# Message gathers and the last expert layer's row transfers with 128 lanes instead of 125

## What was changed

The message gathers, the row gathers and the result scatters of the expert layer move 128 lanes, where three of them carry nothing that is used; TensorE and VectorE still compute on 125. The tiles and indices get 128 partitions for it. The slot tables of the expert layer are computed for 128 lanes, the three extra ones naming token 0 to read and no token to write. The index area `ends` is cleared in partitions 96 to 128 at the start. The code also fills spare lanes of the edge blocks (four loads from ScalarE, row numbers from GpSimd), but the scatters of the edge rows themselves still take lanes 0 to 124.

```diff
-        sorted_rows = [dram(f"sorted{c}", CG[c] * GA * BR, RW) for c in range(len(CB))]
+        sorted_rows = [dram(f"sorted{c}", CG[c] * GA * BR + (128 - P) * EB * CB[c], RW) for c in range(len(CB))]
...
-        ends_kept = dram("ends_kept", P, 3 * ET)
+        ends_kept = dram("ends_kept", 128, 3 * ET)
...
-        xh = sb("xh", [P, 2, GT, D])
+        xh_all = sb("xh", [128, 2, GT, D])
+        xh = xh_all[0:P, :, :, :]
         xTg = area("xTg", [128, 2, 2, N])
-        yb = sb("yb", [P, 2, GT, D])
-        wk_area = sb("wk", [P, 2 * GT * D])
-        wk = wk_area[:, :].rearrange("p (s t d) -> p s t d", s=2, t=GT)
+        yb_all = sb("yb", [128, 2, GT, D])
+        yb = yb_all[0:P, :, :, :]
+        wk_area = sb("wk", [128, 2 * GT * D])
+        wk = wk_area[0:P, :].rearrange("p (s t d) -> p s t d", s=2, t=GT)
         ends = area("ends", [128, 2 * 8 * N])
         KEPT = 3 * ET
-        src_f, dst_f = ends[0:P, 0:ET], ends[0:P, ET:2 * ET]
+        src_all, src_f, dst_f = ends[:, 0:ET], ends[0:P, 0:ET], ends[0:P, ET:2 * ET]
         not_dst = ends[0:P, 2 * ET:KEPT]
         aT = ends[0:DE, KEPT:KEPT + 2 * N].rearrange("p (s n) -> p s n", s=2)
-        idx_a = sb("idx_a", [P, 2, EB], u32)
-        idx_b = sb("idx_b", [P, 2, EB], u32)
+        idx_all = [sb("idx_a", [128, 2, EB], u32), sb("idx_b", [128, 2, EB], u32)]
+        idx_a, idx_b = (i[0:P, :, :] for i in idx_all)
...
-        pos = big[0:P, 12000:12000 + ET]
+        pos_all = big[:, 12000:12000 + ET]
+        pos = pos_all[0:P, :]
+        spare_rows = x_area[:, 0:ET].bitcast(i32)
...
-        to_row = [idx_a[:, 0, :], idx_a[:, 1, :], idx_b[:, 0, :], idx_b[:, 1, :]]
+        to_row = [idx_all[k // 2][:, k % 2, :] for k in range(NV)]
...
-        mg4 = mid[0:P, 0:4 * HW * D].rearrange("p (s t d) -> p s t d", s=4, t=HW)
+        mg4_all = mid[:, 0:4 * HW * D].rearrange("p (s t d) -> p s t d", s=4, t=HW)
+        mg4 = mg4_all[0:P, :, :, :]
...
-        idx4 = idx_a[:, :, :].rearrange("p s (j k) -> p (s j) k", j=2)
+        idx4 = idx_all[0][:, :, :].rearrange("p s (j k) -> p (s j) k", j=2)
...
-        from_idx = idx_a[:, :, 0:ST]
-        out_idx = idx_b[:, :, 0:ST]
+        from_idx = idx_all[0][:, :, 0:ST]
+        out_idx = idx_all[1][:, :, 0:ST]
         XE = -(-2 * ST * XW // 8) * 8
         assert XE + 2 * HID2 + 8 * D <= 8240
-        xe = big[0:P, 0:2 * ST * XW].rearrange("p (s t d) -> p s t d", s=2, t=ST)
+        xe_all = big[:, 0:2 * ST * XW].rearrange("p (s t d) -> p s t d", s=2, t=ST)
+        xe = xe_all[0:P, :, :, :]
...
+            for spare_lanes in (yb_all[P:128, :, :, :].rearrange("p s t d -> p (s t d)"), wk_area[P:128, :], xh_all[P:128, :, :, :].rearrange("p s t d -> p (s t d)"),
+                                mid[P:128, 9216:10240]):
+                act.dma_start(spare_lanes, a["edge_attr_64"][0:48, :].rearrange("(p r) d -> p (r d)", p=128 - P)).then_inc(s_spare, 16)
...
-                act.activation(to_row[k], pos[:, n], ACT.Copy).then_inc(s_col, 1)
-
+                act.activation(to_row[k], pos_all[:, n], ACT.Copy).then_inc(s_col, 1)
+
+            act.wait_ge(s_const, 2)
...
-                act.activation(idx4[:, slot, :], src_f[:, bass.ds((HB0 + hb) * HW, HW)], ACT.Copy).then_inc(s_idx, 1)
+                act.activation(idx4[:, slot, :], src_all[:, bass.ds((HB0 + hb) * HW, HW)], ACT.Copy).then_inc(s_idx, 1)
...
+            nc.gpsimd.iota(spare_rows, [[128 - P, ET]], base=-P, channel_multiplier=1).then_inc(s_pool, steps.up())
+            pool.wait_ge(s_pool, steps.value())
+            for c in range(len(CB)):
+                n = slice(CFIRST[c] * EB, (CLAST[c] + 1) * EB)
+                i_ = nc.gpsimd.tensor_scalar(pos_all[:, n], spare_rows[:, n], float(CG[c] * GA * BR - (128 - P) * EB * CFIRST[c]), None, ALU.add)
+            i_.then_inc(s_const, 1)
...
-                    nc.gpsimd.indirect_dma_start(sorted_rows[c], bass.IndirectOffsetOnAxis(to_row[k][:, i:i + 1], 0), va[k][:, i, :], None).then_inc(s_put[k], 16)
+                    nc.gpsimd.indirect_dma_start(sorted_rows[c], bass.IndirectOffsetOnAxis(to_row[k][0:P, i:i + 1], 0), va[k][:, i, :], None).then_inc(s_put[k], 16)
...
+            pool.wait_ge(s_spare, 16 * NV)
...
-                    nc.gpsimd.indirect_dma_start(mg4[:, s, i, :], None, h_rows, bass.IndirectOffsetOnAxis(idx4[:, s, i:i + 1], 0)).then_inc(s_gk[s], 16)
+                    nc.gpsimd.indirect_dma_start(mg4_all[:, s, i, :], None, h_rows, bass.IndirectOffsetOnAxis(idx4[:, s, i:i + 1], 0)).then_inc(s_gk[s], 16)
...
-                    nc.gpsimd.indirect_dma_start(out, bass.IndirectOffsetOnAxis(out_idx[:, es, GT * j + t:GT * j + t + 1], 0), yb[:, j % 2, t, :],
+                    nc.gpsimd.indirect_dma_start(out, bass.IndirectOffsetOnAxis(out_idx[:, es, GT * j + t:GT * j + t + 1], 0), yb_all[:, j % 2, t, :],
                                                  None, bounds_check=NODES - 1, oob_is_err=False).then_inc(s_sc[j % 2], 16)
...
-                    nc.gpsimd.indirect_dma_start(xe[:, es, t, :], None, x3_rows, bass.IndirectOffsetOnAxis(from_idx[:, es, t:t + 1], 0)).then_inc(s_xe[j % 2], 16)
+                    nc.gpsimd.indirect_dma_start(xe_all[:, es, t, :], None, x3_rows, bass.IndirectOffsetOnAxis(from_idx[:, es, t:t + 1], 0)).then_inc(s_xe[j % 2], 16)
...
+                if c == 0:
+                    dve.wait_ge(s_const, 2)
...
+            v.memset(ends[96:128, 0:KEPT], 0.0).then_inc(s_dve, st.up())
+            settle()
...
-                v.tensor_tensor(lo_hot[:, s], lo_keys.unsqueeze(1).to_broadcast([P, EB, P]),
-                                g50[:, 10, n].unsqueeze(2).to_broadcast([P, EB, P]), ALU.is_equal).then_inc(s_hot, 1)
+                v.tensor_tensor(lo_hot[:, s], lo_keys.unsqueeze(1).to_broadcast([P, EB, 128]),
+                                g50[:, 10, n].unsqueeze(2).to_broadcast([P, EB, 128]), ALU.is_equal).then_inc(s_hot, 1)
```

More of the change, by code:

```diff
@@ L265, in build @@
         assert o <= 2 * 8 * N
-        va = [area_.rearrange("p (t d) -> p t d", t=EB) for area_ in (
-            yb[:, :, :, :].rearrange("p s t d -> p (s t d)")[:, 0:EB * RW], wk_area[0:P, 0:EB * RW],
-            xh[:, :, :, :].rearrange("p s t d -> p (s t d)")[:, 0:EB * RW], mid[0:P, 9386:9386 + EB * RW])]
-        to_row = [idx_a[:, 0, :], idx_a[:, 1, :], idx_b[:, 0, :], idx_b[:, 1, :]]
+        va_all = [area_.rearrange("p (t d) -> p t d", t=EB) for area_ in (
+            yb_all[:, :, :, :].rearrange("p s t d -> p (s t d)")[:, 0:EB * RW], wk_area[:, 0:EB * RW],
+            xh_all[:, :, :, :].rearrange("p s t d -> p (s t d)")[:, 0:EB * RW], mid[:, 9386:9386 + EB * RW])]
+        va = [v_[0:P, :, :] for v_ in va_all]
+        to_row = [idx_all[k // 2][:, k % 2, :] for k in range(NV)]
         rows2, o = cut(big, BR, 0, NS * GA * RW)
@@ L318, in build @@
         b2rows = wk[0:1, 1]
-        h_row = wk_area[:, GT * D:2 * GT * D].rearrange("p (t d) -> p t d", t=GT)
+        h_row = wk_area[0:P, GT * D:2 * GT * D].rearrange("p (t d) -> p t d", t=GT)
         h_part_r = over("h_part_r", "xg", 0, [P, GT, 2, D])
@@ L354, in build @@
         row3 = xg_area[:, 16 * T:(16 + XW - D) * T].rearrange("p (t c) -> p t c", t=T)
-        lo_hot, o = cut(big, P, 0, EB * P)
+        lo_hot, o = cut(big, P, 0, EB * 128)
         hi_hot, o = cut(big, P, o, EB * E * ST)
@@ L360, in build @@
         token_parts = token_parts.bitcast(bf16).rearrange("p (s t k q) -> p s t k q", s=2, t=EB, k=2)
-        slot_token, slot_none, slot_from, slot_to = (wk_area[0:P, k * E * ST:(k + 1) * E * ST] for k in range(4))
+        slot_token, slot_none, slot_from, slot_to = (wk_area[:, k * E * ST:(k + 1) * E * ST] for k in range(4))
         slot_from, slot_to = slot_from.bitcast(u32), slot_to.bitcast(u32)
@@ L382, in build @@
         hi_keys, o = cut(ends, P, o, E * ST // 2)
-        lo_keys, o = cut(ends, P, o, (P + 1) // 2)
+        lo_keys, o = cut(ends, P, o, 128 // 2)
         left, o = cut(ends, P, o, E)
@@ L387, in build @@
         before_b, ones_b = before_b.bitcast(bf16)[:, 0:P], ones_b.bitcast(bf16)[:, 0:P]
-        hi_keys, lo_keys = hi_keys.bitcast(bf16), lo_keys.bitcast(bf16)[:, 0:P]
+        hi_keys, lo_keys = hi_keys.bitcast(bf16), lo_keys.bitcast(bf16)
         logit3, sum3, mean3, hot3 = (r.rearrange("p (t e) -> p t e", t=T) for r in (logit, sum_part, mean_part, expert_hot))
-        from_idx = idx_a[:, :, 0:ST]
-        out_idx = idx_b[:, :, 0:ST]
+        from_idx = idx_all[0][:, :, 0:ST]
+        out_idx = idx_all[1][:, :, 0:ST]
         XE = -(-2 * ST * XW // 8) * 8
         assert XE + 2 * HID2 + 8 * D <= 8240
-        xe = big[0:P, 0:2 * ST * XW].rearrange("p (s t d) -> p s t d", s=2, t=ST)
+        xe_all = big[:, 0:2 * ST * XW].rearrange("p (s t d) -> p s t d", s=2, t=ST)
+        xe = xe_all[0:P, :, :, :]
         w1E = mid[:, 0:2 * 2 * HID2].rearrange("p (s c f) -> p s c f", s=2, c=2)
@@ L413, in build @@
         dst_in = [a["dst"][CFIRST[c] * EB * P:(CLAST[c] + 1) * EB * P].rearrange("(p i) -> p i", p=P) for c in range(ND)]
```

(25 more changed lines are left out.)

## What the kernel has to compute

```python
# layer 1: edge features summed by source node, then an MLP
sums = segment_sum(edge_attr, src)                    # 100000 x 64 -> 6250 x 64
h = relu(concat([ln(x), sums / counts, u]) @ W1 + b1)
x = x + h @ W2 + b2
# layer 2: experts combined with the same top-2 weights for all tokens
x = x + ffn0(ln(x))
# layer 3: messages between nodes
h = ln(x) @ W
msgs = h[src] * (deg_inv_sqrt[src] * deg_inv_sqrt[dst])[:, None]
x = x + segment_sum(msgs, dst)
# layer 4: each token to its best of 8 experts, at most 977 tokens each
buf = zeros(E, C, D).at[idx, pos].set(ln(x))
y = relu(buf @ w1 + b1) @ w2 + b2
x = x + y[idx, pos] * prob
```

## Where the time went without the edit

| what | value |
|---|---|
| time, median of 3 (range) | 3130.39 us (3128.7 to 3136.04) |
| time of the profiled execution | 3149.7 us |
| its span | 3147.8 us |
| busy: PE, DVE, ACT, POOL | 72%, 61%, 30%, 66% of the span |
| granted TensorE clock, mean | 0.828 |
| chain that ended last: PE, POOL, DVE, issue | 50%, 17%, 13%, 12% |
| moved by DMA | 358.37 MB, mean 114 GB/s |
| gathers of messages | 400, first at 1948.6 us, last at 2609.1 us |

### Profiler output for the unedited kernel

The page is one execution under the profiler, slowest core; times in us unless marked ns, Lnnn a source line. Parts: engine busy times, 40 slices in busy tenths (PEclk is TensorE's granted clock), DMA queues, the critical chain, the costliest instruction groups (busy, mean ns, idle before and its releaser), DMA issues.

```text
span 3147.8 us, 49410 instructions
## 1 busy us (share of the span) xinstructions
PE 2261.2 (72%) x14401; PEld 2068.8 (66%) x14402; DVE 1909.6 (61%) x2789; ACT 960.0 (30%) x2698; POOL 2076.4 (66%) x1728
## 2 busy tenths in 40 slices
PE   0000047678788884899799995888887876599897
PEld 0000036557688884877599994777676665599897
DVE  8889976632232221236576666774554447599997
ACT  0000002220011111013266663345454441355453
POOL 5777877777766677301056664667777774588887
PEclk9999998875555555569899997888898889699999
DMA  6543344554444434312201123566666666423231
GB/s 205 151 116 93 84 123 141 146 161 101 99 105 109 107 92 119 85 43 79 67 21 59 59 59 113 156 166 176 170 170 179 192 179 182 113 64 85 62 90 35
DMA packets 342450, 358.37 MB, mean 114 GB/s; under 512 B 210345, under 2 KB 249625, under 8 KB 342062
## 3 DMA queue, kind: packets, MB, share of 16 engines
q1 hardware_dynamic: 210475, 196.63, 21.4%
q0 software_dynamic: 105984, 93.52, 13.0%
q10 hardware_dynamic: 25853, 66.46, 6.8%
HBM read 241.19 MB, written 122.74 MB: 116 GB/s over the span
## 4 chain that ended last, share of the span: by engine, by line
PE 50%; POOL 17%; DVE 13%; issue 12%; DMA 3%; another core or an unknown queue 2%; ACT 1%; SPq 0%; DVEq 0%; ACTq 0%; POOLq 0%
POOL sorted L1111 16%; PE ps L2172 15%; PE ps L2340 5%; PE ps L2321 5%; PE ps L2221 3%; PE ps L2331 3%; DMA h_in_r<-h_parts 2%; PE ps L2199 2%; PE ps L2276 2%; PE ps L2278 2%; PE ps L2277 2%; PE ps L2298 1%; PE ps L2299 1%; PE ps L2297 1%
## 5 line engine op out<-in xcount | busy, mean ns | idle before, releaser
L2172 PE MATMUL ps<-big 128*128 128x65 f32 x2380 | 534.6, 418 | 129.9 <-issue 103.4
L2172 PEld LDWEIGHTS ps<-big 128*128 128x128 f32 x2380 | 517.0, 331 | 148.8 <-issue 147.8
L1187 POOL DMA_INDIRECT mid<-h_rows,idx_a x400 | 484.3, 1211 | 188.4 <-issue 118.2
L2340 PE MATMUL ps<-adj,h_in_r 128*128 128x304 f32 (+3 forms) x980 | 251.5, 384 | 90.6 <-issue 69.5
L1111 POOL DMA_INDIRECT sorted<-yb,idx_a x200 | 239.3, 1196 | 102.2 <-issue 58.7
L1525 DVE TENSOR_TENSOR big<-ps,big 128x1792 f32<-128x1792 f32 x85 | 171.8, 2021 | 222.2 <-PE ps L2172 107.9
L1120 POOL TENSOR_TENSOR rstd<-var,neg_half 125x2 f32<-125x2 f32 (+1 forms) x75 | 64.2, 856 | 344.1 <-DVE var L1580 343.9
L1111 POOL DMA_INDIRECT sorted<-xh,idx_b x200 | 237.3, 1186 | 79.3 <-issue 58.8
L1758 DVE TENSOR_TENSOR mid<-ps,xTg 128x256 bf16<-128x256 f32 (+1 forms) x245 | 122.8, 501 | 268.1 <-PE ps L2331 130.1
L1111 POOL DMA_INDIRECT sorted<-wk,idx_a x200 | 237.5, 1187 | 69.4 <-issue 59.4
L1111 POOL DMA_INDIRECT sorted<-mid,idx_b x200 | 237.3, 1187 | 69.2 <-issue 59.1
(11 more groups left out here) (369 smaller groups left out, 6393.8 us busy)
## 6 DMA issues: line engine op xcount, KB each, us to landing
h_in_r<-h_parts SPq DMA_DIRECT2D x245, 256.0 KB
big<-sorted ACTq DMA_DIRECT2D x85, 469.0 KB
sorted<-hT SPq DMA_DIRECT2D x73, 469.0 KB
mid<-in_L_ffn_w SPq DMA_DIRECT2D x16, 1024.0 KB
hid_x<-hT ACTq DMA_DIRECT2D x25, 500.0 KB
mid<-hid_x SPq DMA_DIRECT2D x25, 500.0 KB
h_parts<-h_part_r SPq DMA_DIRECT2D x25, 480.0 KB
mid<-h_rows,idx_a POOLq DMA_INDIRECT x400
```

Source lines behind the costliest of these rows:

```text
L1187: nc.gpsimd.indirect_dma_start(mg4[:, s, i, :], None, h_rows, bass.IndirectOffsetOnAxis(idx4[:, s, i:i + 1], 0)).then_inc(s_gk[s], 16)
L2172: i_ = mm(banks[:, bass.ds(o_, CW)], node_hot[:, s % 2, i, :], rows2[:, s, i, 0:CW], start=False, stop=True, skip_group_check=True)
L2340: i_ = mm(ps[:, c, 0:w], h_in_r[:, slot, k, c * 128:(c + 1) * 128], adj[:, s, 0:w], start=(first and k == 0), stop=(last and k == 1))
```

## Forecast, written ahead of the run

The prediction took GpSimd and TensorE to bound the stage from 1948 to 2625 us together. It summed 3130.4 - 23 (gather waits) + 2 (start) - 1 (last stage) = 3108 us, between 3070 and 3142.

## Timing with the edit

Run time went up by 2.6%.

The kernel after takes 3213.68 us in the median of 8 runs (3208.49 to 3229.71), against 3132.8 us before: a ratio of 1.0263, 95% interval 1.0244 to 1.0281, so it is slower by 81 us. Its profiled execution took 3225.44 us, with a span of 3223.6 us. The forecast was 3108 us.

A forecast was written before the change was run, and what follows sets the result against it.

The forecast's parts named there:

- What bounds the stage: Stage from 1948 to 2625 us: GpSimd (602.5 us of gathers and issue gaps) and TensorE (about 15% idle) share the bound.
- That gathers would land sooner: Message gathers of 128 rows, spread over 16 DMA engines instead of 5, might land sooner and more evenly.
- That this gives back a third of GpSimd's 70.2 us of waits, -23 us: Message-gather stage: GpSimd regains at most 70.2 us of waits; a third is taken, as TensorE's idle must shrink too: -23 us.
- The added start, +2 us: Start, VectorE's chain to the first scatter: clearing 2400 columns adds about 2 us; GpSimd's eight new operations fit in its waiting.
- The expert layer, -1 to -2 us: Last stage: its row gathers and scatters may give 1 to 2 us back; the sum takes -1.
- The way to slower: Message gathers: issue on GpSimd grows 0.1 us each, adding 40 us, perhaps half showing, 3150 us; slower given 0.18.

## Review

### Why the prediction was wrong

The prediction expected 3108 us, down from 3130.4; the kernel took 3213.68 us, against 3132.8 before. The main cause of the outcome is the 128 lanes of the message gathers: with them alone taken back to 125 the kernel took 3112.6 us against 3141.18 us before, a gain of 0.8%, so they alone cost 101 us (3213.68 less 3112.6), or 108 us by the ratios of the two kernels to the kernel before, each measured beside it (1.0263 and 0.9917). The gathers come in blocks of five, one block for each window of edges that TensorE sums; the turn is the time from the start of one gather to the next. With 128 lanes TensorE's ends become known late while GpSimd issues gathers densely: 18 of the 64 window sums whose semaphore is on record had it raised 5.7 to 9.0 us after their recorded end (late ends), which stopped ScalarE, VectorE, the loads of `h_parts` and then TensorE itself, and the stage from the first message gather to the last window sum grew from 673.5 to 774.6 us. Of these 101 us, 78 are idle time of TensorE and 23 are the same work done at a lower granted clock, 0.81 instead of 0.87 in the mean of the stage. With one small operation behind each 128-lane gather none was over 5 us late, the stage took 654.1 us and the kernel 3111.25 us.

- **What bounds the stage** was read as GpSimd and TensorE together, GpSimd with 602.5 us of issue in about 662. For GpSimd this does not hold: its gathers fell from 1211 to 949 ns and it still finished later, since its idle time before them rose from 188.4 to 387.7 us; and with an operation behind every gather, more work for it than before the change, the stage was the shortest of all. TensorE's idle time was put down to landings of `h_parts`. In the trace of the kernel before, its products and their weight loads waited 7.4 us for those and 23.8 us for ScalarE; the remaining 175.8 us have no wait that the profile shows, so that reading is neither shown nor ruled out.
- **That gathers would land sooner** was right. From the end of a block's last gather on GpSimd to its last recorded landing the median fell from 3.2 to 1.8 us, and that of a load of `h_parts`, from its issue, from 3.6 to 2.6 us. The rule of the Trainium skill, page DMA: Bandwidth & Descriptors, section Why a DMA increments its semaphore by 16 and not by 1, that the engine count divides the row count, agrees with the shorter landing and with 112 lanes behaving like 128.
- **That this gives back a third of GpSimd's 70.2 us of waits, -23 us,** is the step that failed. It took the wait for indices as a wait for landings. ScalarE writes a window's indices in its own order, behind the adjacency copies of an earlier window, and did so a median of 20.7 us, and never less than 11.0 us, after the last gathers of that slot had landed even before the change. The earlier landing had no one who waited for it. Nothing was to be won there. What came in its place had no term in the sum: the late ends, with which GpSimd's waits for indices grew from 68.7 us in 22 to 259.4 us in 52 and the stage by 101 us.
- **The added start, +2 us,** came out in size by luck. The first edge scatter moved from 27.86 to 29.99 us, but not by the clear of 2400 columns, which ran at 399.4 us and took 2.06 us there. ScalarE's table load of 1.28 us, which had run at 13.51 us in idle time, now began at 27.14 us, behind a wait and just ahead of the first indices. Another 0.76 us were VectorE's: its first operations at 4.5 us took 0.85 and 0.90 us instead of 0.22 and 0.28, while GpSimd ran a new operation of 0.80 us, so GpSimd's new work wasn't free either. That this work slowed VectorE is argued from the times alone. At the last scatter, at 1285.5 instead of 1283.1 us, the delay was still there; at the first message gather it can't be made out, as that came at 1938.0 to 1949.1 us in the kernels with this start, against 1948.6 us before.
- **The expert layer, -1 to -2 us,** had the right sign and the wrong size. From its first gather to the end it took 416.4 us instead of 440.5. Its 64 row gathers fell from 1376 to 1048 ns in the mean and its 64 scatters from 1366 to 1114 ns, together 37 us less of GpSimd, which also splits the hidden values that TensorE waits for. TensorE was busy for 383.3 of 408 us instead of 390.0 of 432. All kernels with 128 lanes there took 415.9 to 423.6 us, 17 to 25 us less than before; that the shorter transfers are their reason is argued, as no run undid them alone.
- **The way to slower** was said to be a longer issue on GpSimd, 0.1 us more each. The issue got 0.26 us shorter. The time ended on the slower side all the same, and the shorter issue was most of the trouble: with 128 lanes, the turn held at 1.50 us and a pause between blocks, the loss was gone.

More bytes or the three added lanes are not the cause: with gathers of 112 lanes, 10% fewer bytes of messages than before, the kernel took 3223.59 us and had 18 late ends. Nor is it the order of blocks alone: with 1.07 us or more between them, but a turn of 1.25 us, 13 late ends stayed and the kernel took 3198.03 us. Nor the turn alone: at 1.50 us but with blocks in direct succession 6 stayed, none over 5.6 us, and it took 3149.2 us. So both matter, the turn more. Where each block waits for the landing of the one before, no end was over 5 us late, but 38 of 68 were 2.1 to 4.1 us late, GpSimd needed at least 8.4 us a window, and the kernel took 3155.41 us. The effect is an old one made longer: before the change 30 of 68 recorded sums had a delay of over 2 us, up to 4.0 us, and TensorE had only 2 idle gaps of over 5 us in the stage, against 15 after it.

What stays open is what in the chip raises TensorE's semaphores late. In one case the late end came at 2601.38 us and TensorE's next ones at once after it, at 2601.43, 2601.49 and 2601.53, where the records have 0.82 us of products among them. That speaks for work done in time and told late, but a matmul's end in the profile is modelled, and a sum that really stood still isn't ruled out. Nor is the pace the whole of it. With gathers of 125 lanes, at a turn of 1.51 us and with many blocks in direct succession, the stage took 660.1 us; with 128 lanes, at 1.50 us and in direct succession, 692.7 us. Something else that comes with 128 lanes is left in these 33 us. What it is, the way the rows are spread over the DMA engines or another thing, no run shows, and there is no 125-lane gather at a turn of 1.25 us to compare. The two runs with 112 lanes and with an operation behind every gather are single executions; the 100 us that they turn on are far above the spread of the others.

### What to carry to other kernels

A transfer that gets cheaper to issue is issued more densely, and what else runs then has to be looked at, above all the waits of engines that don't touch that transfer. Before a gain is put on a wait for an index or a buffer, ask when the data for it had landed: here it had been there for some 20 us, so a faster transfer could give nothing. And where every engine is less busy and the DMA share falls too, look in the timeline for one long wait that ends on several engines in the same 0.1 us; its releaser is what came late.

### What the chip showed that was not expected

- An indirect gather of 128 rows took GpSimd 949 ns, one of 112 rows 934 ns, and one of 125 rows 1211 ns: fewer rows can take longer. The idle time between two of a block stayed 0.30 us.
- While GpSimd issued 128-row gathers with a turn of 1.25 us, ten in direct succession, TensorE's semaphores rose up to 9.0 us after its records ended; in 16 of the 18 cases the late one rose 2.0 to 2.3 us after the end of the tenth gather's issue, and 0.5 to 0.8 us after its last recorded landing. With a small GpSimd operation behind every gather, a turn of 1.50 us and 1.07 us or more between blocks, the longest delay was under 3 us. With 125-row gathers at a turn of 1.52 us it was 4.0 us.
- The software queue counted 63,744 packets after and 105,984 before, 80 fewer for each of the 528 transfers that got 128 lanes, while the bytes rose from 93.52 to 94.36 MB.
